# First loads and the normalisation of x in smaller pieces, with new instruction orders, in a pre-norm attention and FFN block

### Which function is being tuned?

```python
def _layernorm(x, axis=-1, eps=1e-05):
    m = jnp.mean(x, axis=axis, keepdims=True)
    v = jnp.var(x, axis=axis, keepdims=True)
    return (x - m) / jnp.sqrt(v + eps)
...
        x = normalized_resid_pre
        q = jnp.einsum('bpd,hdk->bphk', x, Qs) + Qbs
        k = jnp.einsum('bpd,hdk->bphk', x, Ks) + Kbs
        v = jnp.einsum('bpd,hdk->bphk', x, Vs) + Vbs
        scores = jnp.einsum('bqhk,bKhk->bhqK', q, k) / np.sqrt(D_HEAD).astype(np.float32)
        S = scores.shape[-1]
        causal = jnp.triu(jnp.ones((S, S), dtype=bool), k=1)
        scores = jnp.where(causal, jnp.float32(IGNORE), scores)
        attn = jax.nn.softmax(scores, axis=-1)
        z = jnp.einsum('bKhk,bhqK->bqhk', v, attn)
        out = jnp.einsum('bqhk,hkd->bqd', z, O) + Ob
...
            scale = jnp.max(jnp.abs(xb), axis=-1, keepdims=True) / 6.0
            scale = jnp.maximum(scale, jnp.float32(1e-12))
            xn = xb / scale
            idx = jnp.searchsorted(_MID, jnp.abs(xn))
            q = _GRID[idx] * jnp.sign(xn) * scale
...
        gate = fp4_linear(x, w_gate)
        y = fp4_linear(x, w_up)
        h = jax.nn.silu(gate) * y
        return fp4_linear(h, w_down)
    x = L0_attn_normalized_resid_pre
    x = x + _L0_attn_ref(_layernorm(x, axis=-1), L0_attn_Qs, L0_attn_Qbs, L0_attn_Ks, L0_attn_Kbs, L0_attn_Vs, L0_attn_Vbs, L0_attn_O, L0_attn_Ob)
    x = x + _L0_ffn_ref(_layernorm(x, axis=-1), L0_ffn_w_gate, L0_ffn_w_up, L0_ffn_w_down)
```

### What was edited?

- Batch 0 of x, which comes in two halves on two queues, is waited for and normalised in halves; the second batch is done in one piece as before.
- The Q and K weights are loaded and split in groups of 4, 4 and 8 heads; V stays in two groups of 8. The order of the loads on both queues is new, and so is that of the semaphore waits of the projections.
- ScalarE's list begins with the first K and then the first Q weights, and takes the turned x behind them (before, Q came behind it).
- TensorE begins with 12 idle transposes in place of 20, and projects the first pairs in another order; the steps of all four engines are in a new order to the end, with other numbers of idle transposes in the tail. The work itself is the same.

```diff
+    HEADS = [[(0, 4), (4, 8), (8, 16)], [(0, 4), (4, 8), (8, 16)], [(0, 8), (8, 16)]]
+    FIRST_PAIR = (0, 2, 4)
+    X_PARTS = [(0, 0, 2), (0, 2, 4), (1, 0, 4)]
...
-        def load_half(eng, dst, src, g, done):
-
-            half = slice(NH // 2 * g, NH // 2 * (g + 1))
-            eng.dma_start(dst[:, half, :], src[half].rearrange("h d k -> d h k")).then_inc(done[g], 16)
+        def load_heads(eng, n, g):
+
+            heads = slice(*HEADS[n][g])
+            eng.dma_start(w_in[:, n, heads, :],
+                          (wq, wk, wv)[n][heads].rearrange("h d k -> d h k")).then_inc(ld_w[n][g], 16)
+
+        def load_x(eng, k):
+
+            b, a, z = X_PARTS[k]
+            eng.dma_start(x_in[:, b, a:z, :], xv[b][:, a:z, :]).then_inc(x_loaded[k], 16)
...
-                if pj in (0, NPAIR // 2):
-                    pe.wait_ge(wlo_set[n][pj // (NPAIR // 2)], 1)
+                if pj in FIRST_PAIR:
+                    pe.wait_ge(wlo_set[n][FIRST_PAIR.index(pj)], 1)
...
-            warm(20); x_turn(0); warm(7); biases(); project(0, 1); project(0, 0); project(1, 1); project(1, 0)
-            scores(0, 1); vproj(0); scores(0, 0); scores(0, 2); vproj(1); project(2, 0); scores(1, 0); x_turn(1)
...
-            oproj(12); turn_on_pe(15, 1, 1); turn_on_pe(15, 1, 0); oproj(13); turn_on_pe(15, 2, 1)
-            turn_on_pe(15, 2, 0); turn_on_pe(14, 0, 1); values(14); values(15); oproj(14); oproj(15); xq_turn(1)
-            turn_on_pe(14, 0, 0); turn_on_pe(15, 0, 0); turn_on_pe(15, 0, 1); gate_up(1, 0); values_late(14)
-            values_late(15); oproj_late(14); oproj_late(15); gate_up(1, 1); hq_turn(0); xq_turn(2); warm_end(5)
-            gate_up(2, 0); gate_up(2, 1); warm_end(30); xq_turn(3); warm_end(7); gate_up(3, 0); gate_up(3, 1); down(0)
-            hq_turn(1); warm_end(5); warm_end(26); down(1); hq_turn(2); down(2); hq_turn(3); down(3); warm_end(5)
-            warm_end(5)
...
+            warm(12); x_turn(0); warm(7); biases(); project(0, 1); project(0, 0); project(1, 0); project(1, 1)
+            scores(0, 1); scores(0, 2); scores(1, 2); scores(0, 0); scores(1, 0); project(2, 0); project(3, 0)
+            project(2, 1); project(3, 1); scores(1, 1); scores(2, 1); vproj(0); vproj(1); vproj(2); scores(2, 0)
...
+            oproj(13); turn_on_pe(15, 1, 0); turn_on_pe(15, 2, 0); turn_on_pe(14, 0, 1); values(14); values(15)
+            oproj(14); oproj(15); turn_on_pe(14, 0, 0); turn_on_pe(15, 0, 1); turn_on_pe(15, 0, 0); values_late(14)
+            values_late(15); xq_turn(1); oproj_late(14); oproj_late(15); gate_up(1, 0); gate_up(1, 1); warm_end(7)
+            xq_turn(2); warm_end(3); gate_up(2, 0); gate_up(2, 1); warm_end(25); xq_turn(3); hq_turn(0)
+            gate_up(3, 0); gate_up(3, 1); warm_end(16); hq_turn(1); down(0); down(1); warm_end(4); hq_turn(2)
+            down(2); warm_end(4); hq_turn(3); down(3)
...
-                sp.dma_start(x_in[:, 0, 0:2, :], xv[0][:, 0:2, :]).then_inc(x_loaded[0], 16)
-                load_half(sp, wk_in, wk, 0, ld_k)
+                load_x(sp, 0)
+                load_heads(sp, 1, 0)
                 for n, src in enumerate((bq, bk, bv)):
                     sp.dma_start(brow[NPAIR * n:NPAIR * n + NPAIR, :],
                                  src.rearrange("(p a) k -> p (a k)", a=2)).then_inc(ld_b, 16)
-                load_half(sp, wv_in, wv, 1, ld_v)
-                load_half(sp, wq_in, wq, 1, ld_q)
-                load_half(sp, wk_in, wk, 1, ld_k)
+                load_heads(sp, 1, 1)
+                load_heads(sp, 2, 1)
+                load_heads(sp, 0, 2)
+                load_heads(sp, 1, 2)
...
-            def x_root(b):
-
-                pool.wait_ge(x_vars, b + 1)
-                nc.gpsimd.tensor_tensor(xrstd[:, :], xvar[:, :], half_pow[:, :], ALU.pow).then_inc(x_rstd, 1)
+            def x_root(k):
+
+                _, a, z = X_PARTS[k]
+                pool.wait_ge(x_vars, k + 1)
+                nc.gpsimd.tensor_tensor(xrstd[:, a:z], xvar[:, a:z], half_pow[:, a:z], ALU.pow).then_inc(x_rstd, 1)
...
-                act.wait_ge((ld_q, ld_k, ld_v)[n][g], 16)
-                nc.scalar.activation(w_hi[n][:, 512 * g:512 * g + 512].rearrange("p (h k) -> p h k", k=DH),
-                                     (wq_in, wk_in, wv_in)[n][:, NH // 2 * g:NH // 2 * (g + 1), :],
-                                     ACT.Copy, scale=W_SCALE[n]).then_inc(whi_set[n][g], 1)
+                a, z = HEADS[n][g]
+                act.wait_ge(ld_w[n][g], 16)
+                nc.scalar.activation(w_hi[n][:, DH * a:DH * z].rearrange("p (h k) -> p h k", k=DH),
+                                     w_in[:, n, a:z, :], ACT.Copy, scale=W_SCALE[n]).then_inc(whi_set[n][g], 1)
...
-                act.dma_start(x_in[:, 0, 2:4, :], xv[0][:, 2:4, :]).then_inc(x_loaded[0], 16)
-                load_half(act, wq_in, wq, 0, ld_q)
-                act.dma_start(x_in[:, 1, :, :], xv[1]).then_inc(x_loaded[1], 16)
-                load_half(act, wv_in, wv, 0, ld_v)
+                load_x(act, 1)
+                load_heads(act, 0, 0)
+                load_heads(act, 2, 0)
+                load_heads(act, 0, 1)
+                load_x(act, 2)
...
-            load_first(); keep_high(1, 0); take_x(0); keep_high(0, 0); keep_high(2, 0); take_biases(); keep_high(2, 1)
-            keys(0); queries(0); keep_high(0, 1); keep_high(1, 1); queries(1); keys(1); take_v(0); exp(0, 1, 0)
...
+            load_first(); keep_high(1, 0); keep_high(0, 0); take_x(0); take_biases(); keep_high(2, 0)
+            keep_high(1, 1); keys(0); queries(0); queries(1); keep_high(0, 1); keys(1); keep_high(2, 1); exp(0, 1, 0)
+            exp(0, 2, 0); exp(0, 1, 1); exp(0, 2, 1); exp(1, 2, 0); exp(1, 2, 1); keep_high(1, 2); queries(2)
+            exp(0, 0, 0); exp(0, 0, 1); keys(2); exp(1, 0, 0); keys(3); exp(1, 0, 1); queries(3); normalise(0, 2)
...
-            def x_stat(b1):
-
-                dve.wait_ge(x_loaded[b1], (32, 16)[b1])
-                if b1 > 0:
-                    dve.wait_ge(x_normed, NT * b1)
-                for j in range(NT):
-                    nc.vector.bn_stats(xstat[:, j, :], x_in[:, b1, j, :])
+            def x_stat(k):
+
+                b, a, z = X_PARTS[k]
+                dve.wait_ge(x_loaded[k], 16)
+                if b > 0:
+                    dve.wait_ge(x_normed, NT * b)
+                for j in range(a, z):
...
+            def x_var(k):
+
+                _, a, z = X_PARTS[k]
+                dve.wait_ge(x_stats, k + 1)
+                nc.vector.tensor_scalar(xvar[:, a:z], xmv[:, a:z, 1], EPS, None, ALU.add).then_inc(x_vars, 1)
+
+            def x_norm(k):
+
+                b, a, z = X_PARTS[k]
+                dve.wait_ge(x_rstd, k + 1)
                 if b > 0:
                     dve.wait_ge(xt_done, b)
-                for j in range(NT):
+                for j in range(a, z):
...
-            x_stat(0); x_var(0); x_norm(0); keep_low(1, 0); x_low(0); keep_low(0, 0); keep_low(2, 0); x_stat(1)
-            keep_low(2, 1); keep_low(1, 1); x_var(1); row_max(0, 1, 0); row_max(0, 1, 1); row_max(0, 0, 0)
...
+            x_stat(0); x_var(0); x_stat(1); x_var(1); x_norm(0); x_norm(1); keep_low(0, 0); keep_low(1, 0); x_low(0)
+            keep_low(2, 0); keep_low(1, 1); x_stat(2); row_max(0, 1, 0); row_max(0, 2, 0); row_max(1, 2, 0)
```

More of the change, by code:

```diff
@@ L143, in preln_block_kernel @@
         wt_done, wt_taken = sem("wt_done"), sem("wt_taken")
-        x_loaded = [sem("x_loaded0"), sem("x_loaded1")]
+        x_loaded = [sem(f"x_loaded{k}") for k in range(len(X_PARTS))]
         x_stats, x_vars, x_rstd, x_normed = sem("x_stats"), sem("x_vars"), sem("x_rstd"), sem("x_normed")
@@ L493, in _ @@
[L493 to L502, removed]
@@ new lines, in _ @@
+            scores(0, 1); scores(0, 2); scores(1, 2); scores(0, 0); scores(1, 0); project(2, 0); project(3, 0)
+            project(2, 1); project(3, 1); scores(1, 1); scores(2, 1); vproj(0); vproj(1); vproj(2); scores(2, 0)
+            vproj(3); x_turn(1); vproj(4); vproj(5); vproj(6); scores(3, 0); scores(2, 2); project(4, 1)
+            scores(3, 2); scores(3, 1); project(4, 0); vproj(7); vproj(8); vproj(9); project(5, 1); scores(4, 1)
+            vproj(10); project(5, 0); values(0); scores(4, 2); scores(4, 0); project(6, 0); scores(5, 2)
@@ new lines, in _ @@
+            scores(5, 1); values(1); project(6, 1); oproj(0); scores(5, 0); vproj(11); vproj(12); project(7, 0)
+            scores(6, 1); project(7, 1); scores(6, 2); values(2); scores(6, 0); scores(7, 0); project(8, 1)
+            scores(7, 1); values(3); oproj(1); project(8, 0); project(9, 0); oproj(2); scores(7, 2); project(9, 1)
+            values(4); scores(8, 2); oproj(3); scores(8, 1); vproj(13); scores(8, 0); oproj(4); scores(9, 0)
+            values(5); scores(9, 2); project(10, 0); scores(9, 1); project(11, 0); project(10, 1); values(6)
@@ new lines, in _ @@
```

(47 more changed lines are left out.)

166 lines of the change are left out of this document (63 added, 103 removed).

### What does the profiler show before the change?

How to read it: one execution, slowest core, us unless ns; L and a number is a source line. 1 busy time by engine, 2 the same in 40 slices (tenths; PEclk the granted TensorE clock), 3 DMA queues, 4 the chain that set the end, 5 groups by cost and what they waited for, 6 DMA issues and landing times.

```text
span 182.1 us, 4393 instructions; the slowest of 8 cores (178.9 to 182.5 us)
## 1 busy us (share of the span) xinstructions
PE 173.7 (95%) x1148; PEld 120.1 (66%) x1148; DVE 154.5 (85%) x496; ACT 140.3 (77%) x402; POOL 121.3 (67%) x219
## 2 busy tenths in 40 slices
PE   4869999999999999999999999999999999999985
PEld 4646556656646767656657665675666887798964
DVE  0573899999999989998999899999997469999940
ACT  2077799999989999999999999989978664413040
POOL 3202155759799998998997999979899953315000
PEclk9965999999999999999999999999999999999999
DMA  4887200466764758573837676756764100000001
GB/s 113 197 187 159 56 7 0 119 183 164 210 195 104 203 148 251 140 224 96 229 96 203 201 206 172 213 158 180 214 185 129 29 0 2 0 4 4 25 29 58
DMA packets 20999, 23.18 MB, mean 127 GB/s; under 512 B 10360, under 2 KB 15056, under 8 KB 20976
## 3 DMA queue, kind: packets, MB, share of 16 engines
q1 hardware_dynamic: 15216, 14.82, 30.2%
q0 software_dynamic: 2880, 7.18, 14.8%
q10 hardware_dynamic: 2880, 0.92, 2.1%
HBM read 3.24 MB, written 0.52 MB: 21 GB/s over the span
## 4 chain that ended last, share of the span: by engine, by line
PE 47%; issue 10%; DVE 9%; POOL 4%; SPq 3%; ACT 2%; DMA 2%; DVEq 1%; POOLq 0%; ACTq 0%
PE bank L359 9%; PE bank L325 7%; PE bank L475 5%; PE bank L301 5%; SPq L219 3%; PE bank L461 3%; DVE sc L875 3%; PE bank L428 3%; PE bank L430 3%; DVE w_in L898 2%; PE bank L280 2%; POOL sc L586 2%; DMA pT<-squares 2%; POOL pT L219 2%; PE bank L335 2%
## 5 line engine op out<-in xcount | busy, mean ns | idle before, releaser
L666 ACT ACTIVATE sc<-sc,negmax 128x384 f32<-128x384 f32 (+3 forms) x128 | 70.7, 574 | 1.0 <-DVE negmax L875 0.8
L586 POOL TENSOR_SCALAR sc<-sc,rinv 128x384 f32<-128x384 f32 (+1 forms) x96 | 51.2, 547 | 9.6 <-DVE rinv L885 8.7
L875 DVE CUSTOM_DVE_ANT_0 sc<-bank,mask 128x384 f32<-128x384 f32 (+3 forms) x128 | 55.6, 478 | 1.9 <-PE bank L325 1.9
L325 PE MATMUL bank<-k_sb,q_sb 64*128 64x128 f32 (+3 forms) x256 | 41.4, 452 | 0.3 <-DVE negmax L875 0.2
L359 PE MATMUL bank<-pT,v 128*64 128x384 f32 (+2 forms) x248 | 35.4, 406 | 0.0
L325 PEld LDWEIGHTS bank<-k_sb,q_sb 64*128 64x128 f32 x256 | 21.6, 188 | 15.0 <-issue 9.8
L219 POOL DMA_DIRECT2D pT<-squares x48 | 24.7, 518 | 4.0 <-issue 2.1
L666 ACT ACTIVATION_READ_ACCUMULATOR sc<-sc,negmax 128x1 f32 x128 | 27.3, 214 | 0.0
L219 POOL DMA_DIRECT2D pT<-w_in x42 | 21.8, 520 | 5.0 <-DVE w_in L898 2.9
L359 PEld LDWEIGHTS bank<-pT,v 128*64 128x64 f32 x248 | 15.9, 136 | 13.4 <-issue 10.5
L898 DVE STREAM_TRANSPOSE squares<-sc 128x1024 f32<-128x1024 f32 (+1 forms) x23 | 23.3, 1040 | 1.5 <-DMA pT<-squares 0.6
(11 more groups left out here) (129 smaller groups left out, 296.3 us busy)
## 6 DMA issues: line engine op xcount, KB each, us to landing
pT<-squares SPq DMA_DIRECT2D x70, 80.0 KB, 2.6
pT<-w_in SPq DMA_DIRECT2D x70, 80.0 KB, 2.5
pT<-squares POOLq DMA_DIRECT2D x42, 80.0 KB, 2.6
pT<-w_in POOLq DMA_DIRECT2D x42, 80.0 KB, 2.5
w_in<-in_L_attn_Ks SPq DMA_DIRECT2D x2, 256.0 KB, 7.7
wo_sb<-in_L_attn_O SPq DMA_DIRECT2D x1, 512.0 KB, 5.1
out_x<-y_out SPq DMA_DIRECT2D x4, 128.0 KB, 2.0
pT<-squares SPq DMA_DIRECT2D x10, 48.0 KB, 2.0
```

The costliest lines, as they stand in the source:

```text
L325: last = nc.tensor.matmul(to[a][:, at:at + m], q_sb[rows, hs % 2, P * i:P * i + P], k_sb[rows, hs % 2, 0:m], start=True, stop=True)
L586: last = nc.gpsimd.tensor_scalar(p, p, rinv[:, h % 2, a, i:i + 1], 1.0, ALU.mult, ALU.mult)
L666: last = nc.scalar.activation(p, p, ACT.Exp, scale=-1.0, bias=negmax[:, he % 2, a, i:i + 1], accum_out=rsum[:, he % 2, a, i:i + 1])
L875: last = nc.vector.tensor_tensor_reduce(out=sc[:, h % 2, a, AT[i]:AT[i] + m], in0=bank_at[f"S{c}{a}", h][:, at:at + m], in1=mask[:, SEQ - ...
```

### What were the times without the change?

| | before |
|---|---|
| time, median of 2 runs | 184.89 us (184.33 to 185.45) |
| the profiled execution: its own time | 185.09 us |
| its span on the slowest core (core 2) | 182.5 us |
| spans of the 8 cores | 178.9 to 182.5 us |
| busy on core 2: PE, DVE, ACT, POOL | 173.7, 154.5, 140.3, 121.3 us |
| mean granted clock of the cores | 0.981 to 1.000 |
| bytes moved, DMA share of q1 | 23.18 MB in all, 30.2% |

### Did it help?

Slower: a run takes 6.4% more time than it did.

The kernel after the change took 196.55 us (195.88 to 196.91), the kernel before 184.67 us (183.84 to 185.45): 1.064 times the time before, 95% interval [1.062, 1.067]. It is slower by 6.4%.

A forecast was written before the change was run, and what follows sets the result against it. It took the wait for data at the start as the bound, with all engines nearly full afterwards: 184.9 - 2.3 (start) - 1.5 (clock) + 0.3 (head groups) = 181.4, with the tail 181.0 us, between 177.5 and 185.0.

The forecast's parts named there:

- The first projection comes at about 9.4 us: Start, TensorE: smaller first K and Q loads, copied earlier, let it project 2.3 us earlier than at 11.70 us.
- The clock stays high at the start: First projections, 10 to 15 us: shorter TensorE idle time may keep the clock high on more cores; 1.5 of 3.1 us counted.
- Start and clock give 3.5 us together, and the gain stays until the end: Whole kernel: start 2.3 and clock 1.5 us, less 0.3 for head groups; engines nearly full afterwards, so the gain should stay.
- The new orders are worth plus or minus 2 us, as no operation of theirs goes away: Steady part and tail: new step orders taken at plus or minus 2 us, since only idle transposes go away.
- a little for less waiting in the tail: Tail: less waiting takes the forecast from 181.4 to 181.0 us.
- The rival of the prediction: Full stretch: ScalarE or VectorE wait for one another, several tenths per pair over 16 pairs, 187 us; no chance of its own.

The follow-up runs named there:

- Further mending of the front: The changed kernel with the three VectorE places changed and five more steps of the first 35 us moved on other lists: 193.05 us (191.82 to 194.09).

### Why was the prediction wrong?

**The main cause.** The new orders of the steps made the kernel slower by 13.4 us; the new loads, head groups and halves gave about 1 us. With all of the new loads but the step orders of before, the kernel took 182.86 us, 0.994 [0.989, 0.999] of before; with the new orders too it took 196.55 us. (13.4 us is the difference of the two profiled executions, 196.22 and 182.86 us.) The largest part is lost ahead of 60 us, some 4.6 us, and another 2.6 in 60 to 120 us. The new orders bring the scores of pairs 0 to 3 forward. VectorE must then read those scores out of PSUM before it makes low parts and turns, and ScalarE must copy K and Q between its exponentials; neither list does so in time, so that TensorE has no PSUM bank to write to and stands. On core 0 TensorE is busy for 7.88 and 7.43 us in the two stretches 20 to 30 and 30 to 40 us; before it was 9.94 and 9.86, with the new loads alone 9.21 and 10.00. TensorE was busy for 95% of the span before (with its idle transposes), which leaves it little room to make good what it misses there.

**"The first projection comes at about 9.4 us": right.** It came at 9.72 us, and the first scores at 14.57 instead of 17.11.

**"The clock stays high at the start": right by the record, and only in part by the matmuls.** In 10 to 15 us the core that was slowest before had a granted clock of 0.54, and the core that was slowest after has 1.00. But on that core after, 8 of the 12 matmuls of the first four projections still last 0.63 us, as on the slowest core before, and 0.39 to 0.40 comes only behind 13.72 us. From the first projection to the first scores it takes 4.85 us in place of 5.41, a gain of 0.6. The Trainium skill, page "TensorE: Matmul & The Clock Gate", section "Part 1: The HAM clock gate (the "warmup" mystery)", tells of a gate whose default is the low state and which activity releases; the trace agrees with that order, 0.63 us first and 0.39 behind a stretch of work, though the record of the granted clock reads 1.00 all along. The clock fell later: after the change the granted clock is 0.77 on core 6 in 40 to 50 us, behind 2.7 us of waits, and matmuls of 0.39 us last 0.63. It took part in setting the cores apart. The slowest stood 1.8 us above the median of the cores before, 1.0 with the new loads alone, and 2.4 with the whole change (means of all executions).

**"Start and clock give 3.5 us together, and the gain stays until the end": wrong.** The loads alone gave 1.1 us of wall time. Core 0, which had the full clock in both, went from 179.4 to 179.1 us: its first projection moved by 1.5 us (11.27 to 9.72) and its end by 0.3. The mean of the 8 cores hardly moved, from 180.1 to 180.0 us, so what the loads gave is a slowest core nearer to the others. Engines other than TensorE were nearly full too before the change (ScalarE 20.00 and VectorE 19.17 of 20 us), so the likely reason is that an earlier start of one engine is soon waited off behind another. Taking 4.7 us of TensorE's work out of the kernel before, which gave only 0.9 us, points the same way.

**"The new orders are worth plus or minus 2 us, as no operation of theirs goes away": this is the term that failed.** It measured +13.4 us. On core 0, the same steps with the same loads, it can be split by the 16th copy of z, near the end of attention, and the last copy of y, in the profiled executions. Orders of before: 143.39 and 176.06 us, end 179.1. New orders: 152.20 and 187.36, end 190.4. So 8.8 us are lost up to the 16th copy, and 2.5 us in the tail behind it, and nothing later. The slowest core adds 2.1 us, as the slowest core stands 4.1 us above core 0 where it stood 2.0. Sum: 8.8 + 2.5 + 2.1 = 13.4.

**The 8.8 us.** TensorE's idle time in 20 to 40 us is 4.7 us on core 0 with the new orders and 0.8 with the old ones: 3.9 us. Of the 4.7, it waits 2.3 us for row maxima on VectorE, 1.9 for ScalarE's copies of K and Q and 0.5 for its copy of V. Changing three places of VectorE's list, so that row maxima (and the low part of x of the second batch) come ahead of the low parts of the weights, gave back 3.5 of the 12 us on the chip, to 193.07 us (2.5 against the kernel before as measured beside each), which shows that the waits in the front are a cause. The columns of matmuls that core 0 has finished say how far it is behind: 85.0 thousand by 60 us with the new orders where it had 95.0 with the old ones, which at 0.235 us for 512 columns is 4.6 us, an estimate. From 60 to 120 us it does 114.4 thousand where it did 120.1, another 2.6 us. That part belongs to the order of the full stretch itself: with lists of the new front and the old rest it does 120.4 there, with the old front and the new rest 113.9. The last 1.6 us come between 120 us and the 16th copy of z. What was lost was not recovered: leaving 4.7 us of TensorE's matmuls out behind pair 6 made the changed kernel 4.1 us faster by the medians (2.9 against the kernel before as measured beside each), to 192.41 us, and the kernel before only 0.9 us. In 60 to 80 us TensorE is busy for 20.00 of 20 us in both kernels, although it does less in the new one; the sign that it sets the pace is that VectorE waits for it. Row maxima stand 13.6 us for scores where they stood 1.9 (on the page of the slowest core), and in 60 to 80 us VectorE is busy for 16.84 us where it was for 19.17.

**The tail.** From the 16th copy of z to the last copy of y it takes 35.2 us with the new orders and 32.7 with the old ones, and also 35.2 when only the last third is new. The forecast had "a little for less waiting in the tail", 0.4 us to the good; it came out 2.5 to the bad. Which step of the tail costs that was not tested. In the new list the second turn of the quantised x stands behind the late values, and its copy comes 5.2 us behind the 16th copy of z instead of 1.8.

**The rival of the prediction** named the new orders as the danger, with VectorE or ScalarE in wait for one another over all 16 pairs, at 187 us. The direction was right, and the full stretch does lose some 2.6 us. But more is lost ahead of it, where the scores of pairs 0 to 3 stand early and it is TensorE that waits, and the orders cost 13.4 us where 187 us stood 6 above the forecast of 181.

**What stays open.** Which steps of the full stretch cost the 2.6 us, and what makes the 1.6 us behind 120 us, was not found, nor how much of the 4.6 us is the lower clock (0.83 on core 0 in 30 to 40 us). Times of mixed orders don't tell: lists cut at about 49 us and joined crosswise took 196.07 us with the new front and 1.075 [1.068, 1.082] times the time before with the old front, because each joint made a stall of its own (TensorE busy for 6.59 and 5.99 of 10 us beside it). Putting just the front into its old order took 197.24 us, with a wait of 3.03 us for the copies of V. Further mending of the front, at 193.05 us, did no better than the three places alone: TensorE's idle time mostly moved from 20 to 30 us to 30 to 40 us.

### What carries over to other kernels?

When several engines of a kernel are nearly full in its longest stretch and each runs a fixed list, the order of the lists can be worth more than a few us of load time (here 13.4 us against 1): give it a range of its own, and look, before you call it neutral, at which steps free PSUM banks and whether they moved behind long steps. Don't count an earlier start at its full size unless the engine that starts earlier sets the pace alone; take some of its work away to learn whether it does (here 0.9 of 4.7 us in one order and 2.9 to 4.1 in the other). The time of two half orders joined misleads where the joint makes its own stalls, as it did here; compare the work done away from the joint, and not the busy share.

### What did the runs show of the hardware?

- A VectorE step with two SBUF inputs, 128x512, took 2.17 us while GpSimd ran two scalings of the same size, started 0.26 us later and lasting 1.36 us together; the step just before it, the same operation on other weights, took 0.68. With three steps of VectorE's list changed the two took 1.02 and 1.09 us beside GpSimd's scalings, and these 1.82 in place of 1.36. The Trainium skill, page "SBUF — State Buffer", section "SBUF: two separate sides", says that such a VectorE step and a GpSimd step that reads SBUF exclude each other for a whole instruction instead of sharing, and that the one that starts first holds the port. The trace agrees in size: 1.36 + 0.68 us for the two in turn is 2.04, beside the 2.17 measured from 33.10 us. It does not show the order: by the record VectorE's step started first and still ended last. The delay fell right ahead of the row maximum for which TensorE then waited 2.09 us.
- Cores that run the same program differed in where their clock fell: core 6 had 0.77 in 40 to 50 us after the change, core 0 0.83 in 30 to 40 us and 1.00 in 40 to 50, and cores 1, 2, 3, 5 and 7 had 0.83 in 20 to 30 us and 1.00 behind it. With the three places changed, core 0 had 1.00 in all of its stretches and took 188.5 us in place of 190.4.
- A granted clock of 1.00 did not mean short matmuls at the start. On core 6 after the change it reads 1.00 from 0 to 15 us, and matmuls of 512 columns last 0.63 us until 13.72 us and 0.39 behind it.
